# One front stage in place of preparation, projections and first attention, with q, k and v held on chip

**Profile.** One profiled execution on the slowest core, in us unless ns is written; L12 is line 12 of the kernel. 1 busy time (PEld: TensorE's weight loads), 2 busy tenths in 40 slices (PEclk: granted clock), 3 DMA queues, 4 the chain that ended last, 5 costly groups with the idle time before them and its releaser, 6 DMA issues. The chain is left out here.

```text
span 982.9 us, 24957 instructions
## 1 busy us (share of the span) xinstructions
PE 653.1 (66%) x7907; PEld 557.7 (57%) x7908; DVE 613.0 (62%) x1733; ACT 514.0 (52%) x1011; POOL 341.1 (35%) x398
## 2 busy tenths in 40 slices
PE   1261599999976451038699599706777724599977
PEld 1130588898965341037699599704565611277766
DVE  1292366777768741018588388615665839889987
ACT  1182466676752131017588488603445309888864
POOL 6351244444446177759300000067770700000000
PEclk9997699999985555559799799956878555599999
DMA  6489498999907252134122022122220011000002
GB/s 64 95 279 166 113 107 99 104 112 108 108 6 213 73 159 74 51 101 141 55 67 67 24 66 66 30 69 65 67 63 0 1 33 59 0 1 0 0 22 64
DMA packets 104326, 73.54 MB, mean 75 GB/s; under 512 B 17712, under 2 KB 97728, under 8 KB 104128
## 3 DMA queue, kind: packets, MB, share of 16 engines
q1 hardware_dynamic: 97184, 59.20, 32.0%
q0 software_dynamic: 6064, 13.19, 5.1%
q10 hardware_dynamic: 1008, 0.26, 0.1%
HBM read 45.10 MB, written 24.99 MB: 71 GB/s over the span
## 5 line engine op out<-in xcount | busy, mean ns | idle before, releaser
L1299 POOL DMA_INDIRECT attend_rows<-ys_dram,build_slot x64 | 64.1, 1001 | 185.2 <-POOLq L115 166.7
L1207 ACT ACTIVATE experts_gated<-experts_g_ps,build_gb 102x256 f32<-102x256 f32 x156 | 64.7, 466 | 103.0 <-PE experts_g_ps L1179 103.0
L582 POOL TENSOR_TENSOR attend_split<-attend_probs,attend_split 128x512 bf16<-128x512 f32 x64 | 72.9, 1159 | 97.9 <-ACT attend_probs L720 97.9
L1240 DVE SCALAR_TENSOR_TENSOR experts_z<-experts_u_ps,build_ub,experts_gated 102x256 f32<-102x256 f32 x156 | 68.0, 478 | 20.3 <-issue 10.2
L952 POOL DMA_INDIRECT xs_dram<-build_XHL,build_slot x64 | 61.5, 960 | 37.2 <-issue 19.2
L1179 PE MATMUL experts_g_ps<-experts_xt,part_WG 128*102 128x256 bf16 x468 | 68.2, 285 | 1.5 <-issue 1.3
L1166 PE MATMUL experts_xt_ps<-build_identB,experts_xs 128*128 128x128 bf16 x156 | 16.1, 230 | 77.3 <-issue 77.3
L1191 PE MATMUL experts_y_ps<-part_WD,experts_hh 102*128 x936 | 62.6, 224 | 6.9 <-issue 3.9
L1179 PE MATMUL experts_u_ps<-experts_xt,part_WU 128*102 128x256 bf16 x468 | 66.6, 280 | 0.0
L1226 DVE COPY experts_xt<-experts_xt_ps 128x512 bf16<-128x512 bf16 x39 | 16.2, 415 | 76.9 <-PE experts_xt_ps L1166 76.9
L1191 PEld LDWEIGHTS experts_y_ps<-part_WD,experts_hh 102*128 102x128 bf16 x936 | 58.0, 100 | 9.4 <-issue 8.1
(11 more groups left out here) (291 smaller groups left out, 1826.5 us busy)
## 6 DMA issues: line engine op xcount, KB each, us to landing
part_K<-k_dram SPq DMA_DIRECT2D x96, 128.0 KB, 5.6
part_Q<-q_dram SPq DMA_DIRECT2D x96, 64.0 KB, 5.0
xs_dram<-route_zeros SPq DMA_DIRECT2D x13, 384.0 KB, 5.1
experts_xs<-xs_dram SPq DMA_DIRECT2D x39, 128.0 KB, 2.4
ys_dram<-experts_ys SPq DMA_DIRECT2D x39, 128.0 KB, 1.9
q_dram<-project_q_split SPq DMA_DIRECT2D x8, 512.0 KB, 2.9
k_dram<-project_k_split SPq DMA_DIRECT2D x8, 512.0 KB, 4.0
experts_w<-in_L_ffn_w_dram POOLq DMA_DIRECT2D x16, 256.0 KB, 3.4
```

The costliest lines, as they stand in the source:

```text
L582: pool.tensor_tensor(by_half(split[w][:, 1, :], bank), by_bank(probs[:, bank, :]), by_half(split[w][:, 0, :], bank), ALU.subtract).then_in ...
L1207: last = act.activation(gated[j][:, c * ST:(c + 1) * ST], g_ps[j][0:R0, c * ST:(c + 1) * ST], ACT.Identity, bias=one(T.gb[:, ds(e, 1), j * ...
L1240: last = dve.scalar_tensor_tensor(z[j][:, c * ST:(c + 1) * ST], u_ps[j][0:R0, c * ST:(c + 1) * ST], one(T.ub[:, ds(e, 1), j * HC + c:j * H ...
L1299: pool.indirect_dma_start(rows[g % 2][:, t, k, :], None, T.ys_dram[:, :], bass.IndirectOffsetOnAxis(ap=T.slot[:, k, g * G + t:g * G + t + ...
```

**Starting point.**

| what | value |
|---|---|
| median of 3 runs (lowest to highest) | 985.54 us (984.25 to 990.35) |
| the profiled execution, its span | 984.66 us, 982.9 us |
| PE, PEld busy | 653.1 us (66%), 557.7 us (57%) |
| DVE, ACT, POOL busy | 613.0 us (62%), 514.0 us (52%), 341.1 us (35%) |
| HBM read, written | 45.10 MB, 24.99 MB |

**Reference program.**

```python
def _L0_xattn_ref(q, k, v, Wq, bq, Wk, bk, Wv, bv, Wo, bo, w_rel):
    qh = (q @ Wq.T + bq).reshape(bs, Lq, H, DK).transpose(0, 2, 1, 3)
    kh = (k @ Wk.T + bk).reshape(bs, -1, H, DK).transpose(0, 2, 1, 3)
    vh = (v @ Wv.T + bv).reshape(bs, -1, H, DK).transpose(0, 2, 1, 3)
    scores = jnp.einsum('bhid,bhjd->bhij', qh, kh)
    t = jnp.einsum('bhid,rd->bhir', qh, w_rel)
    idx = jnp.arange(Lq)[:, None] + jnp.arange(Lq)[None, :]
    bias = jnp.take_along_axis(t, idx[None, None], axis=-1)
    attn = jax.nn.softmax((scores + bias) / jnp.sqrt(jnp.float32(DK)), axis=-1)
    out = jnp.einsum('bhij,bhjd->bhid', attn, vh)
    return out.transpose(0, 2, 1, 3).reshape(bs, Lq, D) @ Wo.T + bo
...
x = x + _L0_xattn_ref(_layernorm(x), ctx_1024, ctx_1024, L0_xattn_Wq, ...)
x = x + _L0_ffn_ref(_layernorm(x), ...)
x = x + _L1_xattn_ref(ctx_1024, ctx_1024, _layernorm(x), ...)
x = x + _L1_ffn_ref(_layernorm(x), ...)
```

**Change tried.**

`prepare`, `project0` and `attend0` become one stage, `front`, in one block. The q planes and k planes stay in on-chip tiles; k is kept dense, with the tokens of four batches interleaved, and the loads into the attention's Q and K tiles copy from chip to chip and leave out the zeros, which are set once in each of three K tiles. A key matmul takes every fourth column of such a tile. The values of all batches are projected in the 8 groups and kept in `V_dense`; in the pair loop four VectorE copies for each pair, last in its step, place them in `V`, where before two ScalarE copies and two VectorE subtractions took them from PSUM. Several bias loads of single elements become row loads that TensorE turns, and the position windows are built by VectorE. The groups are unrolled, and the pair loop has bodies of six pairs behind eight written out.

```diff
@@ load_planes @@
 def load_planes(sp, T, g, v):
-    for par in range(2):
-        for s in range(3):
-            row = par * 48 + s * 16
-            sp.dma_start(T.Q[v][row:row + 16, :, :],
-                         T.q_dram[2 * TERM_HIGH[s] + par, :, ds(g * AT, AT)]
-                         .rearrange("(hp r) t -> r hp t", r=16)).then_inc(T.planes_in[v], 16)
-            sp.dma_start(T.K[v][row:row + 16, :, :],
-                         T.k_dram[TERM_W[s], :, ds(g * 2 * AT, 2 * AT)]
-                         .rearrange("(hp r) t -> r hp t", r=16)).then_inc(T.planes_in[v], 16)
+    for s in range(3):
+        for par in range(2):
+            row = s * 32 + par * 16
+            sp.dma_start(T.Q[v][row:row + 16, :, :], T.q_planes[:, 2 * TERM_HIGH[s] + par, ds(g * AT, AT)])\
+                .then_inc(T.planes_in[v], 16)
+            for h2 in range(2):
+                sp.dma_start(T.K[v][row + h2 * DK:row + (h2 + 1) * DK, :, h2, :, :].rearrange("p h j b -> p h (j b)"),
+                             T.k_planes[h2 * 64:h2 * 64 + 64, TERM_W[s], ds(g, 1), :]).then_inc(T.planes_in[v], 16)
+LOADS = 6 + 12
...
@@ front: tiles @@
+        T.Q = Q = [a.sb(f"Q{v}", [QROWS, HP, AT], BF16) for v in range(BUFS)]
+        T.K = K = [a.sb(f"K{v}", [QROWS, HP, 2, SEQ, 2 * AG], BF16) for v in range(BUFS)]
+        T.q_planes = q_planes = a.sb("q_planes", [P, 4, NT], BF16)
+        T.k_planes = k_planes = a.sb("k_planes", [P, 2, AGROUPS, AT], BF16)
+        V_dense = a.sb("V_dense", [P, 2, TILES, D], BF16)
+        k_full = a.sb("k_full", [P, 2, SEQ, 2 * AG])
...
@@ front: SyncE @@
+                def group(g):
+                    at_least(sp, ct_done, g - 3)
+                    sp.dma_start(cx[g % 4], c_d[:, g * G:(g + 1) * G, :]).then_inc(c_in[g], 16)
+                    sp.dma_start(T.X[:, g * G:(g + 1) * G, :], x_d[:, g * G:(g + 1) * G, :]).then_inc(x_in[g], 16)
+                group(0)
...
+                sp.wait_ge(k_zero, BUFS)
+                sp.wait_ge(q_low, 2)
+                sp.wait_ge(k_low, 1)
+                load_planes(sp, T, 0, 0)
...
+                def load(g, v):
+                    sp.wait_ge(st_ready, 2 * AG * (g - BUFS + 1))
+                    load_planes(sp, T, g, v)
+                load(BUFS, 0)
...
@@ front: GpSimd, per group h @@
+                        pool.tensor_tensor(k_planes[:, 1, 2 * h:2 * h + 2, :],
+                                           k_full[:, :, :, :].rearrange("p a j b -> p a (j b)"),
+                                           k_planes[:, 0, 2 * h:2 * h + 2, :], ALU.subtract).then_inc(k_low, 1)
+                        pool.wait_ge(ln.xn_ready, h + 1)
+                        pool.wait_ge(bo_ready, 1)
+                        pool.tensor_tensor(T.X[:, h * G:(h + 1) * G, :], T.X[:, h * G:(h + 1) * G, :],
+                                           T.bo0[:, :].unsqueeze(1).to_broadcast([P, G, D]), ALU.add).then_inc(biased, 1)
...
@@ front: GpSimd, per pair of batches @@
-                        pool.tensor_copy(cg[u % 2][:, :, :, :],
-                                         T.ctxT[:, ds(p * P, P)].rearrange("p (b t) -> p b t", t=SEQ).unsqueeze(2)
-                                         .to_broadcast([P, 2, 2, SEQ])).then_inc(cg_ready, 1)
...
@@ front: TensorE, per group g @@
+                        pe.matmul(k_ps, T.WT[:, 1, :], T.ctxT[:, g * GT:(g + 1) * GT], start=True, stop=True)\
+                            .then_inc(k_done, 1)
...
+                            n = (g * G + t) * P
+                            last = pe.matmul(v_ps[w][:, t * P:(t + 1) * P], T.ctxT[:, n:n + P], T.WT[:, 2, :],
+                                             start=True, stop=True)
+                        last.then_inc(v_done, 1)
...
+                        pe.matmul(q_ps, T.WT[:, 0, :], xnT[w][:, :], start=True, stop=True).then_inc(q_done, 1)
...
@@ front: TensorE, per pair of batches @@
-                            pe.matmul(by_pair(u, bank)[:, hp, b, :], K[v][:, hp, 2 * t:2 * t + P],
+                            pe.matmul(by_pair(u, part)[:, hp, b, :],
+                                      K[v][:, hp, :, :, (u % AG) * 2 + b].rearrange("r h j -> r (h j)"),
...
-                def values(p, u):
-                    pe.wait_ge(cg_ready, p + 1)
-                    at_least(pe, v_ready, 2 * p)
-                    for b in range(2):
-                        last = pe.matmul(v_ps[:, b * P:(b + 1) * P],
-                                         cg[u % 2][:, b, :, :], T.WT[:, 2, :], start=True, stop=True)
-                    last.then_inc(v_done, 1)
...
-                    if live(p):
-                        values(p, u)
...
@@ front: ScalarE, per group g @@
+                        act.activation(k_full[:, :, :, :].rearrange("p a j b -> p a b j"),
+                                       k_ps[:, :].rearrange("p (a b j) -> p a b j", a=2, j=SEQ), ACT.Identity,
+                                       bias=T.bcol[:, 1:2]).then_inc(k_copied, 1)
+                        act.copy(k_planes[:, 0, 2 * g:2 * g + 2, :],
+                                 k_full[:, :, :, :].rearrange("p a j b -> p a (j b)")).then_inc(k_high, 1)
+                        act.copy(V_dense[:, 0, g * G:(g + 1) * G, :], v_ps[w][:, :].rearrange("p (n d) -> p n d", d=D))\
+                            .then_inc(v_high, 1)
+                        act.copy(xnT[w][:, :], xt_ps[w][:, :]).then_inc(xt_copied, 1)
...
+                        for par in range(2):
+                            act.activation(q_planes[:, par, g * GT + par:(g + 1) * GT:2], q_ps[:, par::2], ACT.Identity,
+                                           bias=T.bcol[:, 0:1]).then_inc(q_high, 1)
...
@@ front: ScalarE, per pair of batches @@
-                        for h2 in range(2):
-                            act.copy(value(w, 0, h2), made(h2)).then_inc(v_high, 1)
...
@@ front: VectorE, ahead of the groups @@
+                for v in range(BUFS):
+                    dve.memset(K[v][:, :, :, :, :].bitcast(F32), 0.0).then_inc(k_zero, 1)
...
@@ front: VectorE, per group @@
+                        dve.tensor_tensor(V_dense[:, 1, g * G:(g + 1) * G, :], v_ps[w][:, :].rearrange("p (n d) -> p n d", d=D),
+                                          V_dense[:, 0, g * G:(g + 1) * G, :], ALU.subtract).then_inc(v_low, 1)
...
+                        for par in range(2):
+                            cols = slice(g * GT + par, (g + 1) * GT, 2)
+                            dve.scalar_tensor_tensor(q_planes[:, 2 + par, cols], q_ps[:, par::2], T.bcol[:, 0:1],
+                                                     q_planes[:, par, cols], ALU.add, ALU.subtract).then_inc(q_low, 1)
...
+                    if s == 0:
+                        dve.memset(q_planes[:, :, NT // 2:].bitcast(F32), 0.0).then_inc(q_zero, 1)
...
+                        for h2 in range(2):
+                            dve.tensor_scalar(Wrel[:, :, h2, :], windows(wrel_rows[:, :]), T.owns[0:QROWS, h2:h2 + 1], None,
+                                              ALU.mult).then_inc(rel_ready, 1)
...
@@ front: VectorE, per pair of batches p (first removed ahead of the shift, then added last in the step) @@
-                        q, w = p - 1, (u - 1) % 2
-                        dve.wait_ge(v_high, 2 * q + 2)
-                        at_least(dve, pv_done, q - 1)
-                        for h2 in range(2):
-                            dve.tensor_tensor(value(w, 1, h2), made(h2), value(w, 0, h2), ALU.subtract).then_inc(v_ready, 1)
...
+                    if live(p - 1):
+                        q, w = p - 1, (u - 1) % 2
+                        at_least(dve, pv_done, q - 1)
+                        for b in range(2):
+                            made = V_dense[64 * b:64 * b + 64, :, ds(q, 1), :].rearrange(
+                                "p a n (hp h d) -> p a (n hp) h d", hp=HP, h=2)
+                            for h2 in range(2):
+                                dve.tensor_copy(V[w][64 * h2:64 * h2 + 64, :, :, b, h2, 0:DK], made[:, :, :, h2, :])\
+                                    .then_inc(v_ready, 1)
...
@@ build @@
-        T.q_dram = nc.dram_tensor("q_dram", [4, P, NT], BF16, kind="Internal").ap()
-        T.k_dram = nc.dram_tensor("k_dram", [2, P, 2 * NT], BF16, kind="Internal").ap()
...
-STAGES = ((prepare, project0, attend0),
+STAGES = ((front,),
```

More of the change, by code:

```diff
@@ L120, in windows @@
     return bass.AP(tensor=row.tensor, offset=row.offset, ap=[row.ap[0], (2, SEQ // 2), (1, SEQ)])
[L123 to L168, removed]
-                for par in range(2):
-                    for s in range(3):
-                        for h2 in range(2):
[L172 to L246, removed]
-                    if kind in ("small", "gates"):
-                        continue
-                    dve.wait_ge(high_done, n + 1)
-                    out, src = result(kind, ring[n % 4], e, 1)
-                    high, _ = result(kind, ring[n % 4], e, 0)
```

(193 more changed lines are left out.)

401 lines of the change are left out of this document (189 added, 212 removed).

**Forecast.** The prediction took empty TensorE time to bound the front and a ring through VectorE to bound the attention loop. From 985.5 us, 41 gained and 27 lost gave 971.5, stated as 970 us, range 950 to 993.

**After the run.** Change in run time: +3.4%.

The changed kernel takes 1020.26 us (median of 4 runs, 1018.31 to 1021.1) beside 985.36 us for the kernel before on the same chip: ratio 1.0341, 95% interval 1.0302 to 1.038. It is 35 us slower.

The account below looks back on a forecast made before the run.

Parts of the forecast that it names:

- a ring of dependences: Attention pair loop: weigh, reciprocal and heads, two maxima, shift, subtract, weigh again; said to set the 5.5 us period.
- The empty time in the front goes: Ahead of the attention: TensorE's idle gaps of 27.60 and 28.30 us go; first keys near 67 us instead of 107.86.
- the 6 us for each of the eight groups: Front: estimated time per group with the added VectorE and ScalarE work, behind about 20 us of start.
- The value matmuls taken from TensorE do not shorten the period: Attention loop: TensorE is busy 58.53 of 60 us, yet removing value matmuls of 0.68 us gives nothing back.
- Four copies at about 0.25 us add 1.0 us to the ring: Attention loop: copies between heads and maxima add 1.0 us, less 0.15 slack: 0.85 us per pair, 27 us in all.
- The 0.15 us taken off: Attention loop: slack subtracted from the copies' 1.0 us, leaving 0.85 us in each pair.
- the statement that VectorE has no slack: Attention loop: VectorE was said to sit in the ring without slack.
- Key weights in every fourth column may load more slowly: Attention loop: strided key reads may load more slowly, with TensorE having room for some of it; no size given.
- The strongest way to the other side: Loop period up 1.4 us from GpSimd waits or strided loads, keys at 80 us: about 1,002 us; slower by over 1%, 0.12.
- The sum of 970 us: Whole kernel: 985.5 - 41 + 27 = 971.5 us, stated as 970.

**Why the prediction was wrong.**

The main cause, stated first: the four value copies for each pair stand in a ring of dependences that sets the period of the attention loop, and half of their time there is VectorE standing still until GpSimd's subtractions end. They took 2.0 us of each step where 1.0 had been forecast, and the mean period grew from 5.52 to 7.42 us. Placing the copies a few lines earlier in VectorE's program, into a wait and away from GpSimd, and changing nothing else took the kernel from 1020.3 to 972.0 us, 1.4% faster than before the change. Leaving them in place and only delaying GpSimd took them to 0.96 us and the kernel to 997.5 us.

- *The empty time in the front goes; first keys near 67 us, 41 us gained.* Right in kind, too large in size. The first keys came at 84.1 us, a gain of 23.7. The step that failed here is the 6 us for each of the eight groups: the later groups came 7.0 us apart, and the third and the fourth were normalized 11 and 12 us after the one before (at 37.5 and 49.9 us). Normalizing a group took VectorE 2.8 us instead of 1.1, since GpSimd's work on the group before runs at the same time. With GpSimd held back until the group is normalized, the first keys came at 74.8 us and the kernel took 1011.2 us, so 9 of the 17 us missed are this. Nearly all of the other 8 lies in the third and the fourth group, which came 9.3 and 10.2 us apart even then. These two also carry the turning of later weights and biases, in front of which TensorE waits over 5 us each time in the changed kernel; whether that is the reason was not tried.
- *The value matmuls taken from TensorE do not shorten the period, because a ring through VectorE sets it.* Right, as far as the runs show. TensorE had fewer matmuls in each step and waited about 1 us for the copied maxima. Only with the copies out of the ring did steps of 5.24 us appear, where most steps before took 5.45 us. They were the rule up to about 180 us; over the whole loop that kernel's mean was 5.93 us, and its attention still took 12 us longer than before the change. Four waits of TensorE for loads, 4.5 us together, may be a part of that; the rest stays open, with its falling clock as a candidate.
- *Four copies at about 0.25 us add 1.0 us to the ring, 0.85 net, 27 us in all.* This is the step that failed, a term of the sum and not the mechanism. The price of one copy was right for a copy that runs alone: 0.19 to 0.25 us. But in each step they met GpSimd's two subtractions, and the four took 2.0 us. The period grew by 1.9 us, and the attention by 61 us instead of 27. The 0.15 us taken off sits badly beside the statement that VectorE has no slack, but its size was right: with the old value subtraction gone, the shift starts 0.43 us behind the copied maxima where it started 0.57 us behind them.
- *Key weights in every fourth column may load more slowly; TensorE has room.* Right. With neighbouring columns the loads fell from 121 to 108 ns and the kernel took 1019.0 us.
- *The strongest way to the other side: a period longer by 1.4 us because copies wait for GpSimd or weight loads stretch the ring, first keys at 80 us, about 1,002 us.* The first of its two reasons is what happened, and its sizes were passed: 1.9 us and 84 us. It was named and given too small a chance. The rows of before could have raised it: GpSimd's subtractions take 2.28 us of each step, start 0.5 us behind the reciprocal, and so cover the place where the copies were put. The collision itself is there to be read, too: VectorE's copy of the maxima, the one short on-chip copy that fell into that time, took 0.32 us and ended at 199.83, just behind the subtractions (199.79). The quickest copy of the maxima in that kernel took 0.17 us.

```profile
197.51 2.28 POOL L582 TENSOR_TENSOR attend_split<-attend_probs,attend_split 128x512 bf16<-128x512 f32 x2 [2.91 <-ACT attend_probs L720]
...
199.51 0.32 DVE L738 COPY attend_maxes<-attend_maxes 128x16 f32<-128x16 f32 x1
```

- *The sum of 970 us.* A gain 17 us too large and a loss 34 us too small; together they are about the 50 us between 970 and 1020.

TensorE's granted clock, 1.00 in the loop before and 0.67 after (windows from 160 to 220 us), did not set the loss. The two groups of matmuls in the ring, the subtraction of the maxima and the weighing, took 0.69 and 0.90 us in a step, before 0.64 and 0.77: 0.2 us of the 1.9. And two added matmuls in the wait raised the clock to 0.84 in a third of the loop's windows, and the period stayed at 7.4 us. The clock is not without effect, though. With GpSimd delayed it was 0.50 for most of the loop, and the same two groups took 0.3 us more in a step than in the changed kernel; the period was 6.2 to 6.6 us before the clock fell to 0.50 and 6.8 to 6.9 us after.

**What to carry to other kernels.**

Before work is moved from one engine's idle place to another engine's program, draw the ring of waits that repeats each step, and see in which of the engine's waits the new instruction can lie: the same four copies cost 48 us at the end of VectorE's step, measured against the same copies right after the addition to x. And price a VectorE instruction from SBUF to SBUF, the on-chip memory, by what GpSimd does at that moment: alone these copies took 0.2 us, beside a GpSimd instruction they lasted until its end, up to 1.15 us.

**What the runs showed of the hardware.**

- A VectorE copy or normalization from SBUF to SBUF, the on-chip memory, stood still until about the end of a running GpSimd instruction: copies of 0.2 us took up to 1.15 us, normalizing instructions of 0.34 us up to 1.31 us. VectorE instructions that read PSUM, the memory that the matmuls write, kept their time beside the same GpSimd work: over both kernels the maxima took 0.68 to 0.69 us and the heads 0.28 to 0.30 us. GpSimd's own subtractions did not change either (1.15 to 1.17 us).
- Loads from SBUF to SBUF, within the on-chip memory of one core, occupied SyncE's queue for 0.60 to 0.70 us each where the loads from DRAM that they replaced had taken 0.32 to 0.39 us; whether the source or the shape of the loads makes this was not tried. At 2.1 us for three, 18 of them take about 12.9 us for two pairs, an estimate from three of the rows around 196 to 202 us. At a period of 7.4 us that was hidden. In the kernel whose copies were moved, with steps of 5.24 us, it was not: four times TensorE waited for a load, 1.8 us at most.
- With GpSimd delayed, TensorE's granted clock was 0.50, the lower of its two levels (1.2 GHz), in windows where its matmuls filled 30.00 of 30 us; in the kernel before it was 1.00, the higher one (2.4 GHz), at 29.3 of 30. A full windows row does not tell at which clock it is full.
